# An audio tower on eight cores: six transfers a group, instead of eight, for the parts of queries and keys

## The edit

The DRAM tensor of a group holds 16 places of 64 rows instead of 2 x 4, of which 12 are written. The even places 0 to 10 are the slots of the queries in order, the odd places 5 to 15 those of the keys. Part 0 goes to places 4 to 9 in one store, part 1 to places 0, 11, 10 and 15 in two stores, and part 2 to places 2 and 13 in one. Queries and keys are then each loaded by one transfer of 6 slots, where they took two each. The pairs of parts in the six slots stand in another order. The stores of part 1 now wait for part 1 alone.

```diff
-KEPT = 4
-KEPT_FIRST = (slice(0, 2, 1), slice(0, 3, 2))
-KEPT_REST = (slice(2, 4, 1), slice(1, 4, 2))
-COPIES = (((0, 3, 0), (1, 3, 3)), ((0, 4, 0), (1, 2, 4)))
+KEPT = 16
+KEPT_PART0 = slice(4, 10, 1)
+KEPT_PART1 = (slice(0, 12, 11), slice(10, 16, 5))
+KEPT_PART2 = slice(2, 14, 11)
+KEPT_SIDES = (slice(0, 12, 2), slice(5, 16, 2))
...
-        GROUP_LOADS = 16 * 4
+        GROUP_LOADS = 16 * 2
...
                 sp.wait_ge(part0_ready, G + 1)
-                for side in range(2):
-                    sp.dma_start(parts_kept[g][side, KEPT_FIRST[side]].rearrange("s p n -> p s n"),
-                                 parts[g][side * 64:(side + 1) * 64, 0:1, :].to_broadcast([64, 2, NT])
+                sp.dma_start(parts_kept[g][KEPT_PART0].rearrange("(c s) p n -> (s p) c n", s=2),
+                             parts[g][:, 0:1, :].to_broadcast([128, 3, NT])
+                             ).then_inc(parts_out[g], 16)
+                sp.wait_ge(part1_ready, G + 1)
+                for places in KEPT_PART1:
+                    sp.dma_start(parts_kept[g][places],
+                                 parts[g][:, 1, :]
                                  ).then_inc(parts_out[g], 16)
                 sp.wait_ge(part2_ready, G + 1)
-                for side in range(2):
-                    sp.dma_start(parts_kept[g][side, KEPT_REST[side]].rearrange("s p n -> p s n"),
-                                 parts[g][side * 64:(side + 1) * 64, 1:3, :]
-                                 ).then_inc(parts_out[g], 16)
+                sp.dma_start(parts_kept[g][KEPT_PART2],
+                             parts[g][:, 2, :]
+                             ).then_inc(parts_out[g], 16)
...
                 for side, dst in enumerate((queries[p], keys[p])):
-                    for first, count, at in COPIES[side]:
-                        sp.dma_start(
-                            dst[at * HD:(at + count) * HD, g * GROUP:(g + 1) * GROUP, :].rearrange(
-                                "p h n -> p (h n)"),
-                            parts_kept[g][side, first:first + count].rearrange(
-                                "s (d h) n -> (s d) (h n)", h=GROUP)).then_inc(copies_in[p][g], 16)
+                    sp.dma_start(
+                        dst[0:KQ_ROWS, g * GROUP:(g + 1) * GROUP, :].rearrange(
+                            "p h n -> p (h n)"),
+                        parts_kept[g][KEPT_SIDES[side]].rearrange(
+                            "s (d h) n -> s d (h n)", h=GROUP)).then_inc(copies_in[p][g], 16)
```

More of the change, by code:

```diff
@@ L290, in audio_tower @@
         left = [sb(f"left{p}", [128, NT]) for p in range(2)]
-        parts_kept = [nc.dram_tensor(f"parts_kept{g}", (2, KEPT, 64, NT), BF16,
+        parts_kept = [nc.dram_tensor(f"parts_kept{g}", (KEPT, 64, NT), BF16,
                                      kind="Internal").ap() for g in range(GROUPS)]
```

## The program it belongs to

```python
power = fft.real ** 2 + fft.imag ** 2
mfcc = log(power @ mel.T + 1e-6) @ dct.T
h = mfcc @ w_proj + b_proj                      # 64 clips x 250 frames x 192
x = layernorm(h)
q, k, v = (split_heads(x @ w.T + b) for w, b in ...)   # 12 heads of 16
logits = einsum('bhtd,bhsd->bhts', q, k) / 4    # causal softmax
h = h + merge(softmax(logits) @ v) @ wo.T
h = h + integer_ffn(layernorm(h))               # 192 -> 768 codes -> 192
```

## Baseline

| | |
|---|---|
| time, median of 3 | 220.66 us (219.6 to 223.89) |
| profiled execution, span of the slowest core | 220.1 us |
| spans of the eight cores | 211.5 to 220.1 us |
| PE busy | 192.7 us, 88% |
| DVE, ACT, POOL busy | 56%, 51%, 37% |
| chain: PE / DMA / SyncE's queue | 49% / 13% / 11% |
| DMA packets, bytes | 25,305, 20.41 MB |
| stores of parts | 96 of 62.5 KB, 3.4 us to landing |
| loads of queries | 48 of 93.8 KB, 3.1 us to landing |
| loads of keys | 24 of 125.0 KB and 24 of 62.5 KB, 3.1 and 3.3 us |

### Profiler output for the unedited kernel

How to read it: one execution, slowest core, us unless ns; L and a number is a source line. 1 busy time by engine, 2 the same in 40 slices (tenths; PEclk the granted TensorE clock), 3 DMA queues, 4 the chain that set the end, 5 groups by cost and what they waited for, 6 DMA issues and landing times.

```text
span 220.1 us, 4830 instructions; the slowest of 8 cores (211.5 to 220.1 us)
## 1 busy us (share of the span) xinstructions
PE 192.7 (88%) x1619; PEld 148.0 (67%) x1619; DVE 123.5 (56%) x341; ACT 113.3 (51%) x282; POOL 80.9 (37%) x214
## 2 busy tenths in 40 slices
PE   7889998597996999898999897988998999977680
PEld 2354785576776687786788685968886887855460
DVE  5401964135545568647764873687486586264630
ACT  2031563256684458477566646755765655643020
POOL 8512250226344136256423643543653243030300
PEclk9955569759997999999999999999999999999999
DMA  3693026643555652536654266436535720010101
GB/s 65 146 250 90 21 68 113 106 104 63 130 111 112 129 123 63 106 81 112 156 116 115 52 148 114 106 53 132 128 98 124 164 76 21 1 30 8 29 6 41
DMA packets 25305, 20.41 MB, mean 93 GB/s; under 512 B 16967, under 2 KB 24959, under 8 KB 25279
## 3 DMA queue, kind: packets, MB, share of 16 engines
q1 hardware_dynamic: 24357, 19.74, 41.3%
q10 hardware_dynamic: 922, 0.34, 0.8%
HBM read 12.24 MB, written 7.68 MB: 91 GB/s over the span
## 4 chain that ended last, share of the span: by engine, by line
PE 49%; DMA 13%; SPq 11%; DVE 9%; POOL 6%; issue 5%; ACT 3%; ACTq 1%; POOLq 0%; DVEq 0%
DMA keys<-parts_kept 6%; PE back_ps L791 5%; SPq L515 5%; DMA queries<-shift_rows 4%; PE front_ps L657 3%; PE back_ps L825 3%; PE logits_ps L718 3%; SPq L502 3%; PE score_ps L677 3%; PE mix_ps L749 3%; DMA frames<-in_frames 3%; PE score_ps L684 3%; PE mix_ps L747 3%; PE mix_ps L763 3%; PE logits_ps L720 2%
## 5 line engine op out<-in xcount | busy, mean ns | idle before, releaser
L1334 DVE TENSOR_REDUCE peak<-score_ps 125x3 f32<-125x375 f32 x96 | 51.7, 544 | 38.6 <-PE score_ps L684 37.4
L1035 ACT ACTIVATE probs<-logits_ps 125x375 f32<-125x375 f32 x96 | 44.9, 486 | 16.3 <-PE logits_ps L722 11.1
L677 PE MATMUL score_ps<-keys,queries 96*125 96x250 bf16 x96 | 27.5, 287 | 5.8 <-DMA keys<-parts_kept 5.2
L718 PE MATMUL logits_ps<-later_keys_t,ident_b 125*125 125x250 bf16 x96 | 27.1, 282 | 2.9 <-DMA queries<-shift_rows 1.8
L684 PE MATMUL score_ps<-ident_b,later_keys_t 125*125 125x250 bf16 x96 | 27.0, 281 | 0.0
L720 PE MATMUL logits_ps<-queries,keys 99*125 99x250 bf16 x96 | 26.3, 274 | 0.0
L1139 POOL TENSOR_TENSOR left<-whole,parts 128x250 f32<-128x250 f32 x24 | 15.9, 661 | 22.8 <-ACT parts L999 22.8
L1157 POOL CAST shift_parts<-peak 125x8 bf16<-125x8 f32 x24 | 4.6, 192 | 50.2 <-DVE peak L1339 50.2
L677 PEld LDWEIGHTS score_ps<-keys,queries 96*125 96x125 bf16 x96 | 13.3, 138 | 13.3 <-DMA keys<-parts_kept 6.3
L679 PE MATMUL score_ps<-keys,queries 96*125 96x125 bf16 x96 | 21.3, 222 | 0.0
L722 PE MATMUL logits_ps<-queries,keys 99*125 99x125 bf16 x96 | 21.0, 219 | 0.0
(11 more groups left out here) (159 smaller groups left out, 407.8 us busy)
## 6 DMA issues: line engine op xcount, KB each, us to landing
parts_kept<-parts SPq DMA_DIRECT2D x96, 62.5 KB, 3.4
queries<-parts_kept SPq DMA_DIRECT2D x48, 93.8 KB, 3.1
keys<-parts_kept SPq DMA_DIRECT2D x24, 125.0 KB, 3.1
keys<-parts_kept SPq DMA_DIRECT2D x24, 62.5 KB, 3.3
out<-result SPq DMA_DIRECT2D x7, 187.5 KB
w_i<-in_w_t SPq DMA_DIRECT2D x2, 576.0 KB, 8.3
frames<-in_frames SPq DMA_DIRECT2D x8, 97.7 KB
queries<-shift_rows ACTq DMA_DIRECT2D x24, 5.9 KB
```

Source lines behind the costliest of these rows:

```text
L677: mm(bank[:, TB:TRI], q_rows[:, TB:NT], k_rows, start=True, stop=False, skip_group_check=True)
L718: mm(bank[:, 0:NT], ident_b[0:TB, 0:TB], later_keys_t[:], start=True, stop=False, skip_group_check=True)
L1035: nc.scalar.activation(probs[G % 2][:, j, :], logits_ps[0:TB, m % 2, 0:TRI], ACT.Exp, scale=HD ** -0.5).then_inc(exp_done, 1)
L1334: v.tensor_reduce(peak[G % 2][:, j, :], score_ps[0:TB, n % 2, 0:TRI].rearrange("p (s k) -> p s k", k=TB), AX, ALU.max).then_inc(max_ready, 1)
```

## Measured

Change in run time: +46.6%.

The changed kernel took 328.23 us (321.64 to 333.48) against 222.27 us for the kernel before. The ratio is 1.466, with a 95% interval of 1.433 to 1.500: slower by almost half. Some executions of either kernel fall in a slower state of the chip; the medians are over all executions, the ratio over the others alone. The profiled execution has a span of 328.4 us on its slowest core.

The account below looks back on a forecast made before the run. The prediction took TensorE to set the pace, waiting on SyncE's queue for keys between 34 and 75 us. Its sum was 220.7 - 1.6 - 1.5 + 0.6 = 218.2 us, between 214.8 and 221.8.

Parts of the forecast that it names:

- What bounds the kernel: TensorE sets the pace of most of the kernel; between 34 and 75 us it waits 4.3 us for loads of keys.
- A store at 0.6 us still and a load of 96 rows at 0.55 us: On SyncE's queue, a group's four stores and two loads take 2.4 + 1.1 instead of 2.4 + 2.15 us.
- 0.6 us given back: On the DMA engines, 6,144 more packets at 60 ns add 23 us each; the later transfer of shifts costs 0.6 us.
- The gain of 3.1 us from fewer issues: On SyncE's queue, fewer issues save 1.6 us on the first load and 1.5 us counted over groups up to 65.4 us.
- The way to slower: The 384-row store takes SyncE twice as long, added writes hold up loads and shifts a microsecond per clip: 224 us.

## Looking back

### Why the prediction was wrong

The main cause: the change put five of its six transfers a group on a few of the 16 DMA engines. The three stores of parts 1 and 2 write two places of 64 rows as an outermost count of 2, and ran on 2 engines; the two loads have an outermost count of 6, the slots, and ran on 6. The engines are counted by the trace's packets of 4 bytes, read as one at the end of a transfer on each engine: a group had 94 fewer of them than in the kernel before, which is 8 x 16 - (16 + 3 x 2 + 2 x 6). With all of them made wide, that is with outermost counts that 16 divides, and the same number of transfers and bytes (some slots then hold other parts than they should), the time fell from 328.2 to 260.8 us, where the kernel before stood at 222 to 226 us. So 67 us of the 106 are this. The second cause is the 6,144 added rows of 500 bytes: the wide form took 226.4 us with 512 rows a group and 260.8 us with 768, measured on two occasions.

- **What bounds the kernel.** The prediction had TensorE as the pace of most of the kernel, with waits for keys that matter only up to 70 us. That holds for the kernel before. In the changed kernel TensorE waited 70.1 us for keys and 12.6 us for the shifts, and its granted clock was 0.76 from 80 to 160 us, where it had been 1.00 from 75 to 150 us. Its idle time (76.4 us more) and its slower instructions (31.9 us more) are together all of the added span.
- **"A store at 0.6 us still and a load of 96 rows at 0.55 us."** This is the step that failed. It priced a transfer by the issues in the trace of the kernel before, and took for granted that the new forms would spread over the engines as the old ones did. In the changed kernel the store behind the third part was issued in a median of 3.2 us and the load of queries in 1.8 us. With all six transfers wide they were issued in 0.43 and 0.55 us, so the figures were about right, but for a width that the change doesn't have. What held SyncE up was the small stores: with the loads alone made wide the load of queries still took 1.8 us, with the stores alone made wide 0.74 us.
- **How large the narrow load is.** This is an estimate, and it supposes that the narrow transfers all use the same two engines, which are also among the six of the loads; the trace names no engine for a packet. Per group these two carry all of the three small stores, 3 x 64 = 192 rows each, a sixteenth of the large store, 24, and a sixth of both loads, 32. That is 248 of 960 packets, where even spreading gives 60. In the trace of the changed kernel a row of 500 bytes took 34 ns on average and one of 2,000 bytes 120 ns, so such an engine needs 216 x 34 + 32 x 120 ns = 11.2 us a group. SyncE's loads came every 10.7 us (24 groups, the first at 35.0 and the last at 281.1 us), close to this, and 24 of these groups are 257 us of the 328. The Trainium skill, page "DMA: Bandwidth & Descriptors", section "Rules for kernel authors", warns that an outermost count below 16 confines the whole transfer to that many engines at most; the 2 and 6 engines counted here agree.
- **"0.6 us given back" for the added rows.** This term was of the right sign and much too small. The kernel before with only these rows added took 21 us more, 243.0 against 221.8 us, and in the wide form with six transfers they cost 34 us against the same form without them (260.8 and 226.4 us; 29 us by the ratios of the medians to the kernel before, 1.15 and 1.02). The prediction put the rows at 23 us of work on each engine and took nearly all of it as hidden. Both were off. In the kernel before with only the rows added each engine was busy for 132.4 us (56.3% of 235.2 us) instead of 90.9 us (41.3% of 220.1 us), 41.5 us more, because the other packets became dearer too: the mean price of a packet went from 60 to 70 ns, and to 82 ns in the wide form (59.3%). Nor was it hidden: TensorE's waits for the small transfer of the shifts, on which the logits of every group depend, went from 1.8 to 9.9 and to 30.3 us.
- **The gain of 3.1 us from fewer issues.** On the first scores it came: they started 2.4 us earlier in the wide form with 512 rows a group. It did not last, as the last scores started when they had before (183.9 and 183.5 us), and the kernel as a whole took 226.4 against 221.8 us, with ranges that overlap. In that form SyncE's queue fell from 11% of the chain to 3%, but DMA rose from 13% to 21%, as the larger loads landed after 4.1 and 5.2 us instead of 3.1 and 3.3 us. What was saved on issuing seems to have been spent on landing.
- **The way to slower.** The prediction named a large store of 384 rows that takes SyncE twice as long, and added writes that hold up loads and shifts, for 224 us. The large store was the quickest to issue, a median of 0.49 us. The held-up loads and shifts came true, but the added writes cost 21 us and more, instead of about a microsecond in each of the 8 clips. Narrow transfers were not among its ways to slower.

The layout of seven blocks of 128 rows, with every part in its right slot and all transfers wide, took 282.4 us with 896 rows a group. Spreading a transfer well doesn't pay for rows that need not be written. What stays open is why 256 rows more a group cost 21 us in eight transfers and about 30 in six. Some packets stood far longer than the rest: 0.3% of the rows of 500 bytes took over 100 ns in the kernel before, 10% with the rows added to it, 18% in the wide form with six transfers, while half of them took 32 ns or less in all three. Whether they waited for the DRAM, for the traffic of the other cores or for something else, no run tells. Nor did any run change the 500 bytes. By the Trainium skill, page "DMA: Bandwidth & Descriptors", section "Specifications", transfers below 512 bytes are read, modified and written; no run here shows that this is what the rows of 500 bytes cost.

### What to carry to other kernels

Before merging transfers, write down the outermost count of both sides of each new one: a merge that puts two places or six slots outermost saves about half a microsecond of issue, and leaves the transfer two or six of the 16 engines. Put a count that 16 divides outermost, if need be by another order of the partitions, as with the loads here: a sum over 16 dims by 6 slots is the same as one over 6 slots by 16 dims. With that order of the loads alone the kernel took 307.6 us instead of 328.2 us. And where small transfers are waited for in every round, don't count added traffic as hidden because the DMA engines are busy for only 41% of the time: here it cost 21 us.

### What the runs showed of the hardware

- A low mean share of the DMA engines does not mean that they are free. The share fell from 41.3% to 27.9% when they became the bottleneck. By the estimate above two of them had 11.2 us of work in each group of 10.7 us, while the mean was low because most of the others had a quarter of the packets or less.
- The counts fit a transfer that ends with one packet of 4 bytes on each engine that it used. Their number, or just the page's packet count after the rows are taken off, then tells the width: 24,357 + 6,144 - 94 x 24 = 28,245, with 94 = 8 x 16 - (16 + 3 x 2 + 2 x 6) fewer such packets in each of the 24 groups.
- The issue of a transfer is a poor sign of its own size: 384 rows over 16 engines were issued in 0.48 us, 128 rows over 2 engines in up to 4.4 us. With the same bytes in wide stores the median for the last store of a group fell from 3.2 to 0.43 us.
- About 70% of TensorE's loss was waiting (76.4 us), and the other 31.9 us came with the lower clock: the scores' matmul of 250 columns took a median of 321 ns, where it had taken 273 ns, at a granted clock of 0.80 over the span instead of 0.93.
